# Moving batch 0's mix of heads in among the score pairs of batch 1, with a reordered end

**Trace summary.** The page is one execution under the profiler, slowest core; times in us unless marked ns, Lnnn a source line. Parts: engine busy times, 40 slices in busy tenths (PEclk is TensorE's granted clock), DMA queues, the critical chain, the costliest instruction groups (busy, mean ns, idle before and its releaser), DMA issues.

```text
span 259.0 us, 7735 instructions
## 1 busy us (share of the span) xinstructions
PE 212.9 (82%) x3387; PEld 151.2 (58%) x3387; DVE 147.3 (57%) x296; ACT 130.0 (50%) x251; POOL 115.4 (45%) x137
## 2 busy tenths in 40 slices
PE   2989599987991878959987897949989899899970
PEld 0436367564561646727565684736766787688860
DVE  0287546565799859671850448871759459140063
ACT  1334157777858134465388515564346415973300
POOL 6659773633365104643089006845345341700042
PEclk9997957998998599797999999997999999999995
DMA  7865534240014000000000001200000001000002
GB/s 205 237 194 195 172 99 156 92 161 3 3 43 132 3 3 5 3 1 1 5 0 0 0 3 53 86 3 0 3 0 1 3 0 40 3 0 0 0 3 84
DMA packets 8419, 12.88 MB, mean 50 GB/s; under 512 B 817, under 2 KB 5633, under 8 KB 8305
## 3 DMA queue, kind: packets, MB, share of 16 engines
q1 hardware_dynamic: 6928, 6.39, 8.8%
q0 software_dynamic: 1024, 5.58, 6.5%
q10 hardware_dynamic: 432, 0.40, 0.6%
HBM read 11.06 MB, written 3.93 MB: 58 GB/s over the span
## 4 chain that ended last, share of the span: by engine, by line
PE 65%; DVE 14%; ACT 7%; issue 5%; POOL 5%; DMA 2%; POOLq 0%; ACTq 0%; DVEq 0%
PE bank L936 19%; PE bank L913 10%; PE bank L922 6%; PE bank L997 6%; PE bank L906 4%; PE bank L1016 3%; PE bank L892 3%; DVE rrec L702 3%; POOL hl_f L372 2%; POOL qx L336 2%; PE bank L987 2%; PE bank L1024 2%; DMA ws<-wall 2%; ACT th_f L492 2%; PE bank L1059 2%
## 5 line engine op out<-in xcount | busy, mean ns | idle before, releaser
L936 PE MATMUL bank<-hh_f,w 128*128 128x512 f32 x112 | 46.9, 419 | 4.9 <-ACT h32a_f L501 1.7
L936 PE MATMUL bank<-hl_f,w 128*128 128x512 f32 x112 | 45.3, 404 | 0.0
L654 DVE TENSOR_REDUCE nmax<-bank 128x8 fp32r<-128x512 f32 (+3 forms) x48 | 28.7, 616 | 20.3 <-PE bank L913 15.3
L432 ACT ACTIVATE ploc<-bank 128x512 f32<-128x512 f32 x32 | 18.9, 598 | 26.5 <-PE bank L922 25.1
L352 POOL TENSOR_TENSOR hs<-pT 128x256 f32<-128x256 f32 x32 | 22.8, 726 | 20.6 <-DVE pT L661 20.3
L913 PE MATMUL bank<-k,qx 32*32 32x64 f32 x2048 | 26.6, 233 | 5.8 <-issue 5.7
L913 PEld LDWEIGHTS bank<-k,qx 32*32 32x32 f32 x2048 | 22.6, 108 | 14.3 <-issue 14.3
L936 PEld LDWEIGHTS bank<-hh_f,w 128*128 128x128 f32 x112 | 21.8, 194 | 11.6 <-issue 2.4
L661 DVE STREAM_TRANSPOSE pT<-ploc 128x512 f32<-128x512 f32 x32 | 22.1, 701 | 10.0 <-ACT ploc L432 9.3
L922 PE MATMUL bank<-nmax,identr 128*128 128x512 f32 (+3 forms) x48 | 25.2, 540 | 2.5 <-DVE nmax L654 2.5
L372 POOL TENSOR_TENSOR hl_f<-h32b_f,hh_f 128x512 fp32r<-128x512 f32 x12 | 15.4, 1297 | 23.7 <-ACT hh_f L496 23.7
(11 more groups left out here) (122 smaller groups left out, 413.9 us busy)
## 6 DMA issues: line engine op xcount, KB each, us to landing
wstage<-wff POOLq DMA_DIRECT2D x5, 512.0 KB, 4.3
w<-wstage POOLq DMA_DIRECT2D x5, 512.0 KB, 3.7
xTs<-xT SPq DMA_DIRECT2D x4, 256.0 KB, 3.7
x<-x SPq DMA_DIRECT2D x4, 256.0 KB, 3.4
tl<-gstage SPq DMA_DIRECT2D x4, 256.0 KB, 3.3
tr<-gstage SPq DMA_DIRECT2D x4, 256.0 KB, 3.7
out<-x SPq DMA_DIRECT2D x4, 256.0 KB, 2.3
gqa<-const SPq DMA_DIRECT2D x2, 128.0 KB, 4.6
```

Of the source, the lines that this page charges most:

```text
L432: nc.scalar.activation(dst, src, ACT.Exp, scale=SCALE).then_inc(p_ready, 1)
L654: nc.vector.tensor_reduce(nmax[:, t % 8, :], sbank(t)[:, 0:UB * n].rearrange("p (u n) -> p u n", n=n), AX.X, ALU.max, negate=True).then_in ...
L936: last = nc.tensor.matmul(ps[:, :], wm, xm, start=(m == 0), stop=(m == len(terms) - 1))
```

**Old kernel.**

- median of 3 runs: 271.31 us (263.36 to 271.73)
- profiled execution, its time: 260.78 us
- its span: 259.0 us
- TensorE busy: 212.9 us (82%)
- VectorE busy: 147.3 us (57%)
- ScalarE busy: 130.0 us (50%)
- GpSimd busy: 115.4 us (45%)
- mean granted clock of TensorE: 0.923

**Task.**

```python
sc = einsum('bhnid,bhnjd->bhnij', Qb, Kw) / sqrt(8)        # 32 queries against 64 keys, masked
local = einsum('bhnij,bhnjd->bhnid', softmax(sc), Vw)
lp = softmax(einsum('bhsd,bhnd->bhsn', GQ, GK) / sqrt(8))   # 64 latents, masked
rem = einsum('bhsn,bhnd->bhsd', lp, GV).reshape(B, S, 64) @ r_out_w
out = sigmoid(Q . gate_local) * local + sigmoid(Q . gate_remote) * rem
x = layernorm(x + out @ w_out)
h = silu((x @ w1.T) * s1) * ((x @ w2.T) * s2)
h = gelu((h @ h1.T) * sh1)
h = gelu((h @ h2.T) * sh2)
x = layernorm(x + (h @ w3.T) * s3)
```

**Patch.** In the joint phase batch 0's four pairs come first and batch 1's four after them; six banks hold the first six local tiles, four the other ten. Batch 0's remote part, denominator and numerator are issued at the tenth and eleventh local tile of the phase on TensorE, its gate, reciprocal and mix at the twelfth to fourteenth tile on VectorE (counted from 0), and its out projection at the fifteenth. In the rounds, the latent values come after the first hidden product and not before it, and the last layer goes chunk by chunk. In all norms the epsilon is added on VectorE in an existing instruction, and one GpSimd instruction goes. At the end, the last layer of batch 2 stands among the hidden products of batch 3, batch 3's last layer goes to four banks, each tile's residual and statistics follow on that tile, and batch 3's result is stored in two halves. The diff, cut to what matters:

```diff
@@ -74,13 +74,13 @@
 ORDER = ([(0, k) for k in range(NT)] + [(1, k) for k in range(NT)]
-         + [(b, NT + 2 * p + i) for b, p in ((0, 0), (0, 1), (0, 2), (1, 0), (0, 3), (1, 1), (1, 2), (1, 3)) for i in range(2)]
+         + [(b, NT + 2 * p + i) for b, p in ((0, 0), (0, 1), (0, 2), (0, 3), (1, 0), (1, 1), (1, 2), (1, 3)) for i in range(2)]
          + [(2, k) for k in range(NSC)] + [(3, k) for k in range(NSC)])
 LOCAL = [tile for tile in ORDER if tile[1] >= NT]
 BOTH = range(2 * NT, 2 * NSC)
 RING = (3, 0, 1, 2)
-WIDE_RING = (3, 0, 1, 2, 4, 5)
-BANK = [WIDE_RING[(t - 2 * NT) % 6] if 2 * NT <= t < 2 * NSC else RING[t % 4] for t in range(len(ORDER))]
+WIDE_RING = (3, 0, 1, 2, 4, 5, 3, 0, 1, 2, 3, 0, 1, 2, 3, 0)
+BANK = [WIDE_RING[t - 2 * NT] if 2 * NT <= t < 2 * NSC else RING[t % 4] for t in range(len(ORDER))]
 def at(b, k):
@@ -105,11 +105,12 @@
         bank = [ctx.enter_context(nc.psum_tensor(f"bank{i}", [P, 512], F32)) for i in range(8)]
         misc = [(bank[4], bank[5]), (bank[6], bank[7]), (bank[6], bank[7]), (bank[6], bank[7])]
-        lat = [(bank[6], bank[7]), (bank[7], bank[6]), (bank[6], bank[7]), (bank[6], bank[7])]
+        lat = [(bank[6], bank[7]), (bank[7], bank[7]), (bank[6], bank[7]), (bank[6], bank[7])]
         rem_bank = [bank[6], bank[7], bank[0], bank[0]]
         lat_values = [bank[6], bank[7], bank[6], bank[6]]
         fb = [(bank[4], bank[5])] * 2 + [bank[4:8], bank[0:4]]
+        tile_bank = bank[5:8] + [bank[0]]
         def sbank(t):
             return bank[BANK[t]]
@@ -291,8 +296,12 @@
             replicate_gates(3)
             store(1)
             store(2)
-            store(3)
-            sp.wait_ge(out_st, 16 * B)
+
+            for i in range(2):
+                t = 2 * i
+                sp.wait_ge(yo_ready, NT * 3 + t + 2)
+                sp.dma_start(out[S * 3 + P * t:S * 3 + P * t + 2 * P, :].rearrange("(t p) d -> p t d", p=P), x1[3][:, t:t + 2, :]).then_inc(out_st, 16)
+            sp.wait_ge(out_st, 16 * B + 16)
         @block.gpsimd
         def _(pool):
@@ -354,9 +362,7 @@
             def inv_std(b, n):
                 pool.wait_ge(ln_stat[n], NLN * b + NLN)
-                nc.gpsimd.tensor_tensor(veps[:, n, b, :], var[:, n, b, :], eps[:, :], ALU.add).then_inc(ln_eps[n], 1)
-                pool.wait_ge(ln_eps[n], b + 1)
-                nc.gpsimd.tensor_tensor(rstd[:, n, b, :], veps[:, n, b, :], mhalf[:, :], ALU.pow).then_inc(ln_rstd[n], 1)
+                nc.gpsimd.tensor_tensor(rstd[:, n, b, :], var[:, n, b, :], mhalf[:, :], ALU.pow).then_inc(ln_rstd[n], 1)
             def normalise(f):
@@ -581,10 +587,9 @@
                     turned(1, i - 9)
                 if i in (9, 11, 12, 13):
                     spread_values(1, [(9, 11, 12, 13).index(i)])
-                if i == 15:
-                    move_remote(1)
             exp(BOTH[-1] - 1)
             exp(BOTH[-1])
+            move_remote(1)
             act.wait_ge(ff_in, 16 * NCHECK)
             sum_low_halves(0)
             sum_low_halves(1)
@@ -660,17 +665,23 @@
                 g, half = TILES[k - NT]
                 nc.vector.transpose(of(b, "pT")[:, g, S * half:S * half + S], of(b, "ploc")[:, k % 2, :]).then_inc(pT_ready, 1)
+            def tile_statistics(b, n, t):
+
+                nc.vector.bn_stats(st[:, n, b, t, :], x1[b][:, t, :]).then_inc(ln_stat[n], 1)
+
             def statistics(b, n):
-                y = x1[b]
                 for t in range(NT):
-                    nc.vector.bn_stats(st[:, n, b, t, :], y[:, t, :]).then_inc(ln_stat[n], 1)
+                    tile_statistics(b, n, t)
+                mean_and_variance(b, n)
+
+            def mean_and_variance(b, n):
                 me, mo, ve, vo = (st[:, n, b, :, i] for i in (1, 4, 2, 5))
                 dve.wait_ge(ln_stat[n], NLN * b + NT)
                 nc.vector.tensor_tensor(lns[:, n, b, 0, :], me, mo, ALU.add).then_inc(ln_stat[n], 1)
                 nc.vector.tensor_tensor(lns[:, n, b, 1, :], me, mo, ALU.subtract).then_inc(ln_stat[n], 1)
-                nc.vector.tensor_tensor(lns[:, n, b, 2, :], ve, vo, ALU.add).then_inc(ln_stat[n], 1)
+                nc.vector.scalar_tensor_tensor(lns[:, n, b, 2, :], ve, D * EPS, vo, ALU.add, ALU.add).then_inc(ln_stat[n], 1)
                 dve.wait_ge(ln_stat[n], NLN * b + NT + 3)
                 nc.vector.tensor_scalar(mean[:, n, b, :], lns[:, n, b, 0, :], 0.5, None, ALU.mult).then_inc(ln_stat[n], 1)
                 nc.vector.scalar_tensor_tensor(lns[:, n, b, 3, :], lns[:, n, b, 1, :], 0.25, lns[:, n, b, 1, :], ALU.mult, ALU.mult).then_inc(ln_stat[n], 1)
@@ -741,6 +752,18 @@
                 nc.vector.tensor_tensor(x1[f][:, :, :], ps[:, :].rearrange("p (t e) -> p t e", t=NT), x1[f][:, :, :], ALU.add).then_inc(y2_ready, 1)
                 dve.wait_ge(y2_ready, f + 1)
                 statistics(f, 1)
+
+            def add_residual_by_tile(f):
+
+                for t in range(NT):
+                    dve.wait_ge(tile_full, t + 1)
+                    nc.vector.tensor_tensor(x1[f][:, t, :], tile_bank[t][:, 0:D], x1[f][:, t, :], ALU.add).then_inc(y2_ready, 1)
+                    if t > 0:
+                        dve.wait_ge(y2_ready, f + t)
+                        tile_statistics(f, 1, t - 1)
+                dve.wait_ge(y2_ready, f + NT)
+                tile_statistics(f, 1, NT - 1)
+                mean_and_variance(f, 1)
             def largest_of_partitions():
@@ -830,22 +853,27 @@
                     for k in range(NT):
                         sum_latents(1, k)
                     latent_rec(1)
+                i = t - BOTH[0]
+                if i == 12:
+                    gate_remote(0)
+                if i == 13:
+                    local_rec(0)
+                if i == 14:
+                    combine(0)
                 if t % 2 == 1 and t > BOTH[1]:
                     transpose(t - 3)
                     transpose(t - 2)
-            gate_remote(0)
+                if i == 6:
+                    pool_tokens(2)
             transpose(BOTH[-2])
             transpose(BOTH[-1])
-            pool_tokens(2)
+            residual(0)
             gate_remote(1)
-            local_rec(0)
-            combine(0)
             largest_of_partitions()
             local_rec(1)
             set_flag()
-            residual(0)
+            normalise(0, 0, x1_ready)
             combine(1)
-            normalise(0, 0, x1_ready)
             spread_latents(2)
             residual(1)
             split_x1(0)
@@ -869,7 +897,7 @@
             for j in range(KC):
                 low_part(3, 1, j)
             add_residual(2, fb[2][0])
-            add_residual(3, fb[3][0])
+            add_residual_by_tile(3)
             normalise(3, 1, yo_ready)
         @block.tensor
@@ -990,19 +1018,29 @@
             def last_layer(f):
-                pe.wait_ge(g2_ready[REGION[f]], turn(f, KC))
+                for m in range(KC):
+                    last_layer_chunk(f, m)
+
+            def last_layer_chunk(f, m):
+
+                pe.wait_ge(g2_ready[REGION[f]], turn(f, m if f > 1 else max(m, 2)) + 1)
                 ps = fb[f][0]
                 for t in range(NT):
-                    for m in range(KC):
-                        last = nc.tensor.matmul(ps[:, D * t:D * t + D], h32(f, 2)[:, m, P * t:P * t + P], w3s[:, m, :],
-                                                start=(m == 0), stop=(m == KC - 1))
-                last.then_inc(ffo_full[REGION[f]], 1)
+                    out_of = tile_bank[t][:, 0:D] if f == 3 else ps[:, D * t:D * t + D]
+                    last = nc.tensor.matmul(out_of, h32(f, 2)[:, m, P * t:P * t + P], w3s[:, m, :],
+                                            start=(m == 0 and (t == 0 or f == 3)), stop=(m == KC - 1), skip_group_check=True)
+                    if m == KC - 1 and f == 3:
+                        last.then_inc(tile_full, 1)
+                if m == KC - 1 and f < 3:
+                    last.then_inc(ffo_full[REGION[f]], 1)
             def transpose_latent(b, p):
                 if p == 0:
                     pe.wait_ge(lat_scaled, NT * b + NT)
-                if p >= 2:
+                if b == 1 and p >= 1:
+                    pe.wait_ge(plT_ready, NG * b + p)
+                elif p >= 2:
                     pe.wait_ge(plT_ready, NG * b + p - 1)
                 elif p == 1 and b >= 2:
                     pe.wait_ge(xhl, 2 * b)
@@ -1027,7 +1063,7 @@
             def local_den(b):
                 pe.wait_ge(hs_ready, local_at(b, 2 * NG - 1) + 1)
                 if b == 0:
-                    pe.wait_ge(p_ready, BOTH[-4])
+                    pe.wait_ge(p_ready, BOTH[6])
                 elif b == 1:
                     pe.wait_ge(rem_gated, 2)
                 else:
@@ -1051,9 +1087,7 @@
             def remote(b):
-                if b < 2:
-                    pe.wait_ge(plT_ready, 2 * NG)
-                else:
+                if b >= 2:
                     pe.wait_ge(p_ready, at(b, NSC - 3) + 1)
```

(58 more changed lines are left out.)

**Effect.** New time over old: 1.021, so slower.

The kernel after took 268.13 us in the median of 4 runs (266.13 to 271.72), the kernel before 267.34 us in 4 runs beside it (259.66 to 271.73). The medians are almost alike because two of the four runs before, but only one of the four after, fell in a slow state; over the other runs the ratio is 1.021, with a 95% interval of 1.013 to 1.029. The change made the kernel slower; whether by more than 2% is open, as the interval lies on both sides of that line. In later runs the kernel before took 266.8 us (median of 19) and 264.9 us (median of 15). Single executions of either kernel lie several us apart, so small steps are judged by several traces or not at all.

A forecast was written before the change was run, and what follows sets the result against it. It took TensorE to bound the joint phase of batches 0 and 1, and VectorE the stretch behind it. Savings of 3.0 + 1.5 + 1.5 = 6.0 us of 260.8 us, 2.3%, turned the 271.3 us median into 265 us, range 255 to 270.

The forecast's parts named there:

- the term of the middle: Joint phase and the stretch behind it: moving batch 0's gate, reciprocal and mix among the last pairs saves 3.0 us.
- of the 6.3 us I estimate half, 3.0, as saved: Last joint-phase pairs: 6.3 us of VectorE work moved into 7.1 us free, mostly short gaps; part delays maxima and transposes.
- the wait of the scores for an exponential: Last pairs of the joint phase: with four banks instead of six, scores wait for an exponential; no separate size given.
- The named way to the other side: Last pairs: reciprocal of 3.4 us and four banks idle TensorE 7 us more; saving eaten, 272 us, about no change.
- slower by over 2%: Whole kernel: outcome given as "slower", chance 0.06, beside faster by over 2% at 0.52 and within 2% at 0.42.
- The rounds: Rounds 2 and 3: later latent values save 0.5 us each; each norm loses a 0.2 us GpSimd add; together 1.5 us.
- The end: Kernel end: addition and statistics overlap last products except one tile, epsilon add goes, last store is halved: 1.5 us saved.

**Why the prediction was wrong.**

The prediction gave 265 us and a gain of 2.3%, the sum of 3.0 us in the middle, 1.5 us in the rounds and 1.5 us at the end. Measured was a loss of 2.1% (ratio 1.021, interval 1.013 to 1.029), with a median of 268.1 us. The direction was wrong, and the term of the middle did it.

**The main cause.** The joint phase and the stretch behind it, up to round 2, were forecast to save 3.0 us and cost 11.0 us in the two profiled executions (65.1 us before, 76.1 us after). The largest step of it is one place in two queues: batch 0's norm was put ahead of batch 1's mix on VectorE, while the power that the norm needs stood behind the spreading of batch 2's queries on GpSimd. VectorE waited 4.06 us for it, and batch 1's mix, on which round 2 hangs, waited too. The kernel after, each part of the change that was undone in it, and the kernel before:

| kernel | joint phase and stretch behind it, us | granted clock of the two | median, us | ratio to before |
|---|---|---|---|---|
| after | 49.2 + 26.9 = 76.1 | 0.72, 0.81 | 268.1 | 1.021 (1.013 to 1.029) |
| with batch 0's three products on VectorE behind the last row maximum and its out projection behind the last shifts | 44.4 + 28.3 = 72.7 | 0.78, 0.80 | 267.8 | no interval |
| with the power ahead of the query spreading on GpSimd | 49.5 + 23.4 = 72.9 | 0.72, 0.85 | 263.7 | 1.004 (1.000 to 1.009) |
| with the norm behind batch 1's mix on VectorE | 48.5 + 23.9 = 72.4 | 0.72, 0.86 | 263.3 | 0.983 (0.969 to 0.997) |
| the same, and batch 0's mix behind the joint phase | 42.6 + 27.9 = 70.5 | 0.72, 0.88 | 263.3 | 0.996 (0.985 to 1.006) |
| the same, and six banks for the scores | 39.1 + 27.9 = 67.0 | 0.78, 0.88 | 260.9 | no interval |
| the same, and the whole middle as before | 42.7 + 26.1 = 68.8 | 0.68, 0.87 | 259.8 | 0.981 (0.958 to 1.003) |
| before | 39.0 + 26.0 = 65.1 | 0.83, 0.87 | 267.3, later 266.8 and 264.9 | 1 |

Either way of taking the wait for the power out gives 3.2 to 3.7 us in the traces and 4.5 to 4.9 us in the medians. The place of batch 0's mix gives 1.9 us in the traces and nothing in the medians. The banks give 3.6 us and 2.4 us, of which the clock may be a part. The last two rows have the same order of pairs, mixes and norms up to round 2, and their joint phases lie 3.7 us apart, at clocks of 0.68 and 0.83. So a step of that size in the joint phase is not settled by one trace. The step of the power does not lie in the joint phase: the stretch behind it repeats to 0.03 us in the last two rows, and two independent edits, with 10 runs each, give the same gain. The second row has a shorter joint phase, at a higher clock, but its median is no better than that of the kernel after.

**The step that failed: "of the 6.3 us I estimate half, 3.0, as saved".** It counted VectorE's free time over the last pairs (7.1 us) against 6.3 us of moved work. With the norm in its old order and four banks, moving the mix among the pairs did not save but cost 1.9 us: the joint phase became 5.9 us longer and the stretch behind it 4.0 us shorter. VectorE's free time was the wait for TensorE's scores, and TensorE was the bound. The denominator, numerator and out projection of batch 0 came with the mix, 4.8 us of TensorE's time in the profile after (56.12 to 58.85 us, and 2.08 us at 72.47 us), and the prediction priced VectorE's share and left out TensorE's. At the same granted clock of 0.72 TensorE was busy 4.8 us longer in the joint phase of the kernel after than in the one with the mix at the tail, and idle 1.7 us longer. VectorE had nothing to do for 5.87 us behind the moved products, and the reciprocal of 3.35 us came after this gap.

**The term that was missing: what the freed stretch would wait for next.** The prediction took it that 6.3 us less of VectorE's work make that stretch shorter by as much as the joint phase does not take. It became 0.9 us longer. The norm's new place, with its power behind 6.2 us of query spreading on GpSimd, had no term in the sum; it is the 3.1 to 3.5 us by which this stretch became shorter when either place was put back. Where the wait was away, the freed 6.3 us were worth 2.2 to 2.6 us against the old 26.0 us, for there VectorE waits 2.67 us, ahead of batch 1's reciprocal, for sums that ScalarE makes.

**Four banks.** The prediction named the wait of the scores for an exponential. It is there, 2.2 to 2.5 us ahead of the last pair, in each trace with four banks, and gone with six. With the mix at the tail the kernel took 260.9 us with six banks and 263.3 us with four. The new order of the pairs shows no cost of its own: with six banks and no mix in it the joint phase took 39.1 us, as before (39.0).

**The named way to the other side.** It said that TensorE stands idle 7 us more and the saving behind is eaten, with 272 us. That is the right mechanism in part. TensorE was idle 3.0 us more and busy 7.2 us more, the latter by the moved products and by a lower granted clock (0.72 against 0.83). It was priced too low, at about no change; "slower by over 2%" had a chance of 0.06, and the measured interval lies on both sides of 2%.

**The rounds: right mechanism, but only in one of them.** Forecast 1.5 us, from 0.5 us in each round by the later latent values and one add less in each norm. Rounds 2 and 3 with what follows them, up to the block of last hidden products, gained 3.0 us in the two profiled executions, nearly all in round 3 (2.86 us). Over the traces of all seven kernels with the new rounds, round 3 gained 1.4 to 2.9 us, and round 2, with 58.8 to 65.0 us against 61.0 us, shows none. The remote product of batch 3 came 27.2 us after the start of that round instead of 28.6. The last layer of batch 1, now chunk by chunk, started 5.3 us after the norm instead of 6.3, since it no longer waits for the last gelu before its first product. This last gain the prediction had not counted.

**The end: right.** Forecast 1.5 us, measured 1.72 us. The end took 36.1 to 36.2 us in all seven traces that have the new end, against 37.84 us.

With the old middle and the new rounds and end, the kernel took 259.8 us against 266.8 us for the kernel before beside it, ratio 0.981 (0.958 to 1.003). The interval just touches no change, but the stretches of the traces show the gain of these two parts as real, 3.1 to 4.6 us; the middle used it up.

**What to carry to other kernels.**

Before work is moved into an engine's free time, ask what the engine waits for there and whether the moved work brings work for that other engine. If the free time is a wait for the bottleneck, and the moved work brings some for the bottleneck too, the gap widens and the work comes on top of it. The Trainium skill (Perfetto Trace Analysis, Optimization Strategy) says that a kernel whose most-contended engine changes may gain by interleaving these regimes. Here it gave nothing: with the norm in its old order the joint phase took 48.5 us with the mix in it and 42.6 us without, and the stretch behind it gave back 4.0 of these 5.9 us. The moved mix brought 4.8 us of work for TensorE.

When an edit that undoes one thing also undoes another, compare it with the run that undoes the other alone. The kernel with the mix at the tail was 4.8 us faster than the kernel after, and all of that was also had by the order of the norm alone.

When work is taken from the head of a chain, walk through every queue behind it in its written order. An instruction that was harmless, a power of 1 us behind 6 us of other work, becomes the bound when what it feeds is moved up. One exchanged pair of lines was worth 3.5 us of a stretch of 26.9 us.

**What the runs showed of the hardware.**

TensorE pauses inside the 128 small score products of a pair, with nothing that the profile shows as the reason. In the kernel after it was 1.85 us at 60.4 us. In the kernel before there were 1.34 us at 59.1 us, and in five of the six experiments 1.15 to 2.04 us at 56.6 to 61.0 us. The one with the mix at the tail and four banks had none there. In the second pair, at about 29 us, the same pause took 2.44 us in the kernel before, 2.72 us in the kernel after, and 3.00 and 4.09 us in two of the experiments, so it is a part of the scatter between joint phases. VectorE's 5.87 us without work in the kernel after contain this pause. No run here tells its cause.

In the kernel after, the pause of 1.85 us and the wait of 2.46 us ahead of the last pair were followed by a granted clock of 0.53 up to the last shift (66.51 to 75.09 us), near the lower level of 1.2 GHz, though TensorE was busy all of these 8.6 us. The same out projection of 8 products took 2.08 us there, and 1.05 us in the kernel before at 76.06 us. The bank wait is not needed for this: with six banks, behind a pause of 1.62 us alone, the clock was 0.61, in the old middle behind 1.15 us 0.54, and in the kernel before behind 1.34 us 0.69; with the mix at the tail and four banks, behind the wait of 2.46 us alone, it was 0.57. Ahead of the pause or wait it had been 1.00 in all of them. In these traces an idle time of TensorE was thus paid a second time, by slower products behind it.

Spreading a batch's queries is four products of 128x512. In the kernel after one took 1.56 us on GpSimd (6.18 us for batch 2) and 0.47 us on VectorE (2.07 us for batch 0), a ratio of 3.0 for the four and 3.3 for one. The Trainium skill (GPSIMD Engine Reference, Elementwise — side-by-side cycle accounting) has a ratio of 1.96 for an elementwise add of 2048 elements; for this operation the measured ratio is the larger. It is this slow spreading that made one place in GpSimd's queue worth 4 us.
